# The second attention: last unit's scores in bank pairs, shorter lag, normalisation after the loop

**Profiler page.** How to read it: one execution, slowest core, us unless ns; L and a number is a source line. 1 busy time by engine, 2 the same in 40 slices (tenths; PEclk the granted TensorE clock), 3 DMA queues, 4 the chain that set the end, 5 groups by cost and what they waited for, 6 DMA issues and landing times. The chain is left out here.

```text
span 1445.2 us, 32822 instructions
## 1 busy us (share of the span) xinstructions
PE 1397.8 (97%) x13744; PEld 582.4 (40%) x13750; DVE 1193.2 (83%) x1612; ACT 1074.8 (74%) x1897; POOL 103.0 (7%) x230
## 2 busy tenths in 40 slices
PE   8999999999997999999999999999999999999987
PEld 4678779444453222223222222232222322222244
DVE  5666576456688999999999999999999999999026
ACT  3222122432575999999999999999999999999972
POOL 0000000100585000000000000000000000000010
PEclk9999999999997999999999999999999999999998
DMA  8523300210000000000000000000000000000000
GB/s 261 218 92 125 149 1 2 64 33 0 2 3 15 6 1 2 2 2 1 2 2 2 1 2 2 2 1 2 2 2 1 2 2 2 2 2 2 2 1 15
DMA packets 23902, 37.07 MB, mean 26 GB/s; under 512 B 4493, under 2 KB 21450, under 8 KB 22986
## 3 DMA queue, kind: packets, MB, share of 16 engines
q1 hardware_dynamic: 23754, 34.97, 7.0%
HBM read 34.44 MB, written 0.52 MB: 24 GB/s over the span
## 5 line engine op out<-in xcount | busy, mean ns | idle before, releaser
L1773 ACT ACTIVATE probs<-banks 128x512 f32<-128x512 f32 (+1 forms) x1632 | 876.4, 633 | 30.3 <-PE banks L1673 24.7
L1815 DVE TENSOR_REDUCE x_cmax<-banks 128x2 f32<-128x986 f32 x780 | 859.4, 1175 | 11.5 <-PE banks L1688 9.9
L1706 PE MATMUL banks<-probs,v_nat 128*9 128x256 f32 x6464 | 511.4, 383 | 2.9 <-ACT probs L1773 0.9
L1673 PE MATMUL banks<-x_qb,kT 64*128 64x512 bf16 (+1 forms) x1632 | 324.0, 379 | 3.7 <-ACT probs L1773 3.7
L1688 PE MATMUL banks<-kT,x_qa 64*128 64x493 bf16 x1560 | 300.6, 382 | 6.0 <-DVE x_cmax L1815 5.3
L1688 PEld LDWEIGHTS banks<-kT,x_qa 64*128 64x128 bf16 x1560 | 75.1, 93 | 338.5 <-DVE x_cmax L1815 264.3
L1673 PEld LDWEIGHTS banks<-x_qb,kT 64*128 64x128 bf16 (+1 forms) x1632 | 144.1, 94 | 99.8 <-ACT probs L1773 45.3
L1706 PEld LDWEIGHTS banks<-probs,v_nat 128*9 128x9 f32 x6464 | 96.9, 88 | 206.6 <-issue 180.9
L769 ACT ACTIVATE a_pr<-kT,a_nmax 128x6404 f32<-128x6404 f32 x8 | 45.1, 5641 | 134.6 <-DVE a_nmax L640 134.6
L698 DVE COPY kT<-banks 128x512 f32<-128x512 f32 (+1 forms) x104 | 69.0, 670 | 53.9 <-PE banks L501 53.8
L542 PE MATMUL banks<-kT,a_ctx 128*128 128x128 f32 (+1 forms) x816 | 109.8, 277 | 3.5 <-DVE kT L698 3.5
(11 more groups left out here) (278 smaller groups left out, 858.8 us busy)
## 6 DMA issues: line engine op xcount, KB each, us to landing
kT<-in_fside_1xSxS_dram SPq DMA_DIRECT2D x6, 3202.0 KB, 10.5
kT<-in_fside_1xSxS_dram SPq DMA_DIRECT2D x12, 512.0 KB, 5.2
a_ctx<-in_ctx_dram SPq DMA_DIRECT2D x12, 256.0 KB, 5.8
m_w<-in_L_ffn_w_gate_dram SPq DMA_DIRECT2D x15, 64.0 KB, 1.8
m_w<-in_L_ffn_w_up_dram SPq DMA_DIRECT2D x15, 64.0 KB, 2.0
m_w<-in_L_ffn_w_down_dram SPq DMA_DIRECT2D x15, 64.0 KB, 1.9
out_dram<-f_z SPq DMA_DIRECT2D x2, 256.0 KB, 2.3
x_sb<-in_x_dram SPq DMA_DIRECT2D x1, 384.0 KB, 7.0
```

Of the source, the lines that this page charges most:

```text
L1673: pe.matmul(bank[0:rows, :], kT[half, pair_of(u), kt * P:kt * P + rows], qb[half, u % 2, :], start=True, stop=True).then_inc(ring_ready, 1)
L1706: mm = pe.matmul(ps[ACC][at:at + HD + 1, first:first + n], vn[0:rows, kt, 2 * pair_of(u) + h, :], probs[0:rows, (u * KT + kt) % PB, h, fir ...
L1773: nc.scalar.activation(probs[0:rows, tile % PB, h, :], bank_of(item)[0:rows, :], ACT.Exp).then_inc(ring_done, 1)
L1815: nc.vector.tensor_reduce(cmax[:, u % 2, job // PIECES, job % PIECES, :], big[:, M_BANK + 2 * (n % 2):M_BANK + 2 * (n % 2) + 2, 0:PN], AX_ ...
```

**Old kernel.**

- time, median of 3 runs: 1446.15 us (1444.59 to 1454.59)
- profiled execution: its time, its span: 1446.94 us, 1445.2 us
- granted TensorE clock: 0.99
- busy: PE, DVE, ACT, POOL: 1397.8, 1193.2, 1074.8, 103.0 us
- stretch 1100 to 1158 us: PE, DVE, ACT busy: 57.55, 57.18, 56.25 of 58 us
- stretch 1345 to 1390 us: PE, DVE, ACT busy: 43.19, 0.43, 45.00 of 45 us
- `x_nmax` (L1822), 15 times: 261 ns each, starts from 518.4 to 1337.8 us
- exponential L1773, 128x512 f32: 633 ns each as recorded
- another ACT copy, L1354, 128x1024 bf16: 990 ns each as recorded
- POOL `x_sb` + `f_bo` (L1645), once: 2347 ns

**Task.**

```python
qh = (q @ Wq.T + bq).reshape(B, Nq, H, D).transpose(0, 2, 1, 3)     # 16 heads of 8
kh = (k @ Wk.T + bk).reshape(B, Nkv, H, D).transpose(0, 2, 1, 3)    # 6404 keys
vh = (v @ Wv.T + bv).reshape(B, Nkv, H, D).transpose(0, 2, 1, 3)
attn = softmax(einsum('bhqd,bhkd->bhqk', qh, kh) * D ** -0.5)
out = einsum('bhqk,bhkd->bhqd', attn, vh).transpose(0, 2, 1, 3).reshape(B, Nq, C)
return out @ Wo.T + bo
```

**Modification.** The scores lag the maxima by 4 slots in place of 7, and the turn of the queries comes 2 slots after a unit's maxima in place of 4. In a slot the maxima's products come before the turns. The output's turn moves from key tile 6 to 17, the other queries' turn from 10 to 32. DVE no longer divides inside the loop: POOL writes sums to `on` and totals to `total`, and DVE divides after the last maxima, in four calls. In the last unit two scores fill a pair of banks (three pairs in turn), and one exponential takes 1024 columns. POOL adds `bo` before the last two outputs' sums.

```diff
-    TURN_AT, SCORES_AT = 4, 7
+    TURN_AT, SCORES_AT = 2, 4
-    KEPT_AFTER, O_BEFORE, QA_BEFORE = 2, 6, 10
+    KEPT_AFTER, O_BEFORE, QA_BEFORE = 2, 17, 32
...
-                wait(pool, o_done, u)
-                nc.gpsimd.tensor_tensor(osum[:, :, :, :], o[:, :, 0, :, 0:HD + 1], o[:, :, 1, :, 0:HD + 1], ALU.add
-                                        ).then_inc(o_summed, 1)
+                link.add(nc.gpsimd.tensor_tensor(
+                    total[:, tiles_of(u), heads_of(u)].unsqueeze(3), o[:, :, 0, :, HD:HD + 1], o[:, :, 1, :, HD:HD + 1],
+                    ALU.add))
+                link.add(nc.gpsimd.tensor_tensor(on[:, tiles_of(u), heads_of(u), :], o[:, :, 0, :, 0:HD],
+                                                 o[:, :, 1, :, 0:HD], ALU.add))
+                link.sync()
+                pool.sem_inc(o_summed, 1)
...
-            for u in range(UNITS - 2, UNITS):
-                sum_output(u)
             pool.wait_ge(g["last"].loaded, 16 * g["last"].LOADS)
             nc.gpsimd.tensor_tensor(g["x"][:, :, :], g["x"][:, :, :],
                                     g["last"].bo[:, :, :].to_broadcast([P, ST, D]), ALU.add).then_inc(bo_added, 1)
+            for u in range(UNITS - 2, UNITS):
+                sum_output(u)
...
+            def free_pair(kt):
+                if kt < WIDE:
+                    pe.wait_ge(ring_done, WIDE_FROM)
+                    pe.wait_ge(piece_maxed, (UNITS - 1) * JOBS)
+                else:
+                    pe.wait_ge(ring_done, score_at(LAST, kt - WIDE, 1) + 1)
...
-                bank = free(item)
+                if u < LAST:
+                    bank = free(score_at(u, kt, h))
+                else:
+                    bank = ps[2 * (kt % WIDE) + h]
+                    if h == 0:
+                        free_pair(kt)
...
+                if mu < UNITS:
+                    for h in (1, 0):
+                        product(mu, job, h)
                 if scored and has_output(su) and kt == O_BEFORE:
                     turn_output(su - 1)
...
-                if mu < UNITS:
-                    for h in (1, 0):
-                        product(mu, job, h)
...
+            def exp_pair(kt):
+                rows, tile, first = tile_rows(kt), LAST * KT + kt, 2 * (kt % WIDE)
+                act.wait_ge(ring_ready, score_at(LAST, kt, 1) + 1)
+                behind, old = divmod(tile - PB, KT)
+                act.wait_ge(pv_done, behind * BATCHES + old // 2 + 1)
+                nc.scalar.activation(probs[0:rows, tile % PB, :, :], big[0:rows, first:first + 2, :],
+                                     ACT.Exp).then_inc(ring_done, 2)
...
-                    if job == OUTPUT_AT and u >= 3:
-                        outputs(u - 3)
...
-            for u in range(UNITS - 3, UNITS):
-                outputs(u)
+            outputs(HP, slice(0, QT), slice(0, HEADS))
+            outputs(UNITS - 2, slice(QT, ST), slice(0, heads_of(UNITS - 2).start))
+            for u in range(UNITS - 2, UNITS):
+                outputs(u + 1, tiles_of(u), heads_of(u))
```

More of the change, by code:

```diff
@@ L1541, in cross_attention_1 @@
         o = sb("x_o", [P, QT, 2, 2, 32])
-        osum = sb("x_osum", [P, QT, 2, HD + 1])
-        rtotal = sb("x_rtotal", [P, QT, 2])
+        total = sb("x_total", [P, ST, HEADS])
         ps, big = g["ps"], g["big"]
@@ L1565, in tiles_of, with heads_of @@
             return slice((u // HP) * QT, (u // HP + 1) * QT)
+        def heads_of(u):
+            return slice(2 * pair_of(u), 2 * pair_of(u) + 2)
         def has_output(u):
@@ L1595, in qb_at @@
             return score_at(u - 1, QB_BEFORE, 0) - 1 if u > 0 else 0
-        WIDE_FROM = ring_start(UNITS - 1)
-        WB = ACC
+        LAST, WIDE_FROM = UNITS - 1, ring_start(UNITS - 1)
+        WIDE, OUTPUT_BANK = 3, 6
         def bank_of(item):
-            return ps[item % SB] if item < WIDE_FROM else ps[(item - WIDE_FROM + WIDE_FROM % SB) % WB]
+            return ps[item % SB] if item < WIDE_FROM else ps[OUTPUT_BANK]
         @block.sync
@@ L1650, in free @@
             def free(item):
-                if item < WIDE_FROM + WB:
+                if item < WIDE_FROM:
                     wait(pe, ring_done, item - SB + 1)
-                    if item == WIDE_FROM:
-                        pe.wait_ge(piece_maxed, (UNITS - 1) * JOBS)
+                elif item == output_at(LAST):
+                    pe.wait_ge(ring_done, output_at(LAST - 1) + 1)
                 else:
-                    pe.wait_ge(ring_done, item - WB + 1)
+                    pe.wait_ge(piece_maxed, (UNITS - 1) * JOBS)
                 return bank_of(item)
+            def free_pair(kt):
+                if kt < WIDE:
+                    pe.wait_ge(ring_done, WIDE_FROM)
+                    pe.wait_ge(piece_maxed, (UNITS - 1) * JOBS)
+                else:
+                    pe.wait_ge(ring_done, score_at(LAST, kt - WIDE, 1) + 1)
             def turn_pair(u, bank, done):
@@ L1668, in score @@
                 rows, half = tile_rows(kt), slice(SLOT * h, SLOT * h + SLOT)
-                item = score_at(u, kt, h)
-                bank = free(item)
+                if u < LAST:
[4 more added lines that the diff above has]
+                        free_pair(kt)
                 if kt == 0 and h == 0:
@@ L1784, in _ @@
                         keep_queries(qb_at(u + 1), qb[:, (u + 1) % 2, :])
-                    for h in range(2):
-                        exp(u, kt, h)
+                    if u == LAST:
+                        exp_pair(kt)
+                    else:
+                        for h in range(2):
+                            exp(u, kt, h)
                     if has_output(u) and kt == KEPT_AFTER:
@@ L1794, in _, with outputs @@
             link = Link(dve, dve_step)
[L1796 to L1801, removed]
+            def outputs(units, tiles, heads):
+                dve.wait_ge(o_summed, units)
+                at, sums = total[:, tiles, heads], on[:, tiles, heads, :]
+                link(nc.vector.reciprocal(at, at))
+                nc.vector.tensor_tensor(sums, sums, at.unsqueeze(3).to_broadcast(list(sums.shape)), ALU.mult
+                                        ).then_inc(o_done, 1)
             nc.vector.tensor_reduce(nmax[:, :], g["cmax0"][:, :, :], AX_X, ALU.max, negate=True
@@ L1807, in _ @@
             nc.vector.memset(ps[ACC][:, :], 0.0).then_inc(acc_zeroed, 1)
-            OUTPUT_AT = SCORES_AT + O_BEFORE + 6
             for u in range(1, UNITS):
```

**Forecast.** DVE's maxima were taken to set the second attention's units, PE close behind, and ACT the last unit. Units 12, last unit 4, shorter lag 2 and end 2 sum to 20 us, 1426 us; predicted 1427 us, range 1419 to 1437.

**Effect.** The edit saved 0.6% of the run time.

The changed kernel takes 1438.14 us, median of 9 runs (1435.29 to 1439.81), against 1446.1 us: a ratio of 0.994, 95% interval 0.9927 to 0.9952, so 8 us less, where 19 us were forecast. The profiled execution took 1439.26 us, its span is 1437.6 us.

The account below looks back on a forecast made before the run.

Parts of the forecast that it names:

- counted 12 us there: Second attention's units: without division and most waits, 57.7 us a unit, 0.8 us less over about 14.5 units.
- PE needs some 57.2 us of its own: Units of the second attention: PE's own need, from which 57.7 us a unit was expected.
- the terms for DVE's reductions and `x_nmax`: DVE's unit: 52 reductions make 57.2 us at 1.10 us each; x_nmax with its waits about 0.35 us.
- three terms for the remaining 1.3 us: DVE's 58.5 us unit beyond reductions: x_nmax with waits about 0.35, division 0.5, waits behind PE's turns 0.46 and 0.19 us.
- if PE rather than DVE sets the units: Rival for the units: the waits stay and the kernel takes some 1433 us; no chance of its own given.
- Its turns come behind the products and further apart, so most of the waits should go: DVE's unit: most of its waits behind PE's turns, 0.46 and 0.19 us, should go.
- The division costs 0.5 us a unit: DVE's loop of maxima: the division moves the next reduction from 1126.92 to 1127.42, 0.5 us.
- The last unit: Bound by ACT at 0.96 us a key tile; paired exponentials make PE the limit, 0.09 us on 50 tiles, 4 us.
- The shorter lag: Before the last unit: three slots less save about 2 us once, the split of the maxima becoming the wait.
- The feared stalls at each of the 15 boundaries: Slower case: PE waits for POOL's split and ACT's copy, 1.7 us each, 25 us back, 1451 us; slower had chance 0.03.
- The end: Last division takes 2.1 us, probably beside POOL's 2.3 us addition; moving that ahead saves 1.5 to 2 us.

**Why the prediction went wrong.**

**The measured cause.** PE, and not DVE, sets the pace of the units (two heads by 512 queries each, 52 slots of PE) in the changed kernel. With part of PE's weighing left out, the kernel took 1424.41 us in place of 1438.14, and its unit fell from 58.27 to 57.29 us with the work of DVE and ACT unchanged. With each of DVE's reductions reading 8% fewer columns (1100 ns recorded in place of 1175), it took 1436.92 us and the unit stayed at 58.25. The prediction took DVE for the limit and counted 12 us there; 3.7 us came (14 units of 58.53 us became 58.27).

**The step that failed: "PE needs some 57.2 us of its own".** DVE's side of the sum was nearly right: freed of PE, a unit of the changed kernel takes 57.3 us, where the terms for DVE's reductions and `x_nmax` make 57.55. (The prediction's three terms for the remaining 1.3 us, 0.35 us, 0.5 and the two waits, add up to 1.5.) PE's side was too low by 1.1 us. An ordinary slot lasts 1.08 us from product to product, and 52 of them are 56.2 us. The 57.2 us leave 1.0 us a unit beside them; the prediction gives no working for it, and the recorded matmuls of the three turns (PE transposing outputs or queries) alone are 0.66 and twice 0.40 us. Measured from product to product, the output's turn adds 0.69 us and 0.16 in the slot behind it, the other queries' turn 0.48 and 0.12, the unit's own queries 0.47, and the passage between two units (a slot without a score, the weighing of the last key tile, a wait for ACT) 0.2 in all. Together that is 2.1 us instead of 1.0, so 58.3 us. Why the slot behind a turn is stretched is read from the code and the trace, and no run tested it: a turn takes a bank from the ring of three that the scores use, ACT has to copy it out (0.60 us) before a score may use it again, and the second score of that slot starts late, released by ACT.

The prediction had the case in a sentence ("if PE rather than DVE sets the units", 1433 us) and took the other one for its sum; busy times of 57.55 us for PE and 57.18 for DVE of 58 us were a hint that PE was the fuller one. 1433 us would have been too low as well: of the 5 us that are left, some 3 are lost at the end of the second attention, told below.

**"Its turns come behind the products and further apart, so most of the waits should go": wrong.** DVE's waits behind turns were 0.46 and 0.19 us and are 0.43 and 0.23. A turn delays the next product whether it stands ahead of a product or behind it, as PE has hardly a moment to spare. With the division's removal alone, the unit was 58.18 us; with turns and lag changed as well, 58.27: those two parts brought the units nothing.

**"The division costs 0.5 us a unit": right for DVE, not for the unit.** Its removal alone brought 1441.87 against 1446.2 us, and the unit fell by 0.35 us, about the time that PE had lost in the second half of a unit to a DVE slightly slower than itself (slots 1.09 us apart in place of 1.08). The rest brought the unit nothing.

**The last unit: direction right, size too large.** Forecast were 4 us, measured 3.2. The prediction put one exponential on a pair of banks at 0.84 us, from recorded durations (633 ns for 512 and 990 ns for 1024 columns), which would have left PE's 0.87 us as the limit. Measured are 0.917 us a key tile in place of 0.980 (by the scores that ACT releases), so ACT still is the limit, and 50 tiles gain 3.2 us. Paces have to be taken from paces: an exponential of 512 columns follows the last after 0.490 us, one of 1024 after 0.917, and the two widths give (0.917 - 0.490) / 512 = 0.83 ns a column and 0.06 us beside it. The Trainium skill states the same slope, 0.833 ns an element for every function ("ScalarE: Activation LUTs", "Step-by-step: what each stage is for"); this case's traces agree.

**The shorter lag: right.** About 2 us were forecast and 1.9 us came, and the wait named, POOL's split, is the one that the trace shows: 0.65 us of PE before the turn. Part of that wait is new: one step of the split takes 0.63 us beside DVE's division of 512 elements, which the change has put there, and 0.22 us in the kernel before. The feared stalls at each of the 15 boundaries did not come: a unit with maxima beside it shows no wait of PE for the split.

**The end: the cause right, the gain lost.** The last division ran beside POOL's addition of 2.35 us and took 2.12 us; with the addition earlier it takes 0.23. The changed kernel shows the same collision moved into the last unit, where DVE has nothing else to do: a division of 384 elements beside that addition takes 2.38 us, where the kernel with the division's removal alone does it in 0.56 us with POOL idle. The Trainium skill ("GPSIMD Engine Reference", "Key points") says that GpSimd shares its SBUF interfaces with VectorE and contends with DVE instructions that have two SBUF inputs; these rows agree. What the prediction did not see: 12 idle matmuls of PE, there to hold the clock, stand between the last turn and the next stage. They took 4.25 us and not 2.84, as the granted clock was lower (0.67 in that stretch), and from the last weighing to the next stage it became 0.9 us longer instead of 2 us shorter. With 4 idle matmuls the next stage started 2.1 us sooner after the last weighing, though the whole time, 1436.61 us, doesn't differ measurably from 1438.14.

**What stays open.** Why the granted clock fell in that stretch, after the same order of work that left it at 1.00 before, was not tried. So it is open how much of the 8.04 us at the end belongs to the change: with part of PE's weighing left out, and the end the same, the clock held, the idle matmuls took 2.84 us, and from the last weighing to the next stage it was 6.4 us, against 7.2 in the kernel before.

**What to carry to other kernels.**

When two engines are both busy for 98 or 99% of a stretch, work taken off one is worth at most the difference to the other: measure each engine's own need before summing gains. For PE, take it from product start to product start in slots of every kind, as a turn cost more here (0.85 us for the output's) than the length of its matmuls (0.66). Moving turns within a full engine's order gained nothing here; and a filler that is there to hold the clock can become the path when the work beside it gets shorter.

**What the hardware showed unexpectedly.**

The granted clock in the same stretch at the end of the second attention, with the same order of PE's work ahead of it (the last weighing, 0.79 us of idle time, four turns, then idle matmuls), differed between the profiled executions of three kernels, one of each. Stretches in time: length, busy us of PE, PEld, DVE, ACT and POOL, granted clock, DMA. Before:

```profile
1397.00:1400.50 3.50, 3.31 (x28) 3.15 (x28) 1.70 (x2) 0.60 (x1) 2.11 (x2) 1.00 0.02 5
```

After:

```profile
1389.00:1394.20 5.20, 4.94 (x28) 4.78 (x28) 0.43 (x2) 0.69 (x2) 0.49 (x2) 0.67 0.01 3
```

With the division's removal alone:

```profile
1395.00:1401.40 6.40, 6.20 (x28) 5.94 (x28) 2.49 (x2) 0.60 (x1) 2.84 (x3) 0.52 0.01 3
```

The 12 idle matmuls took 2.84, 4.25 and 5.32 us. At 0.52 nearly the whole stretch ran at the lower of the two levels, 1.2 GHz; a short idle time ahead of them, 0.79 us here, can thus be followed by either level. The code of the end doesn't decide it either: two more runs have the end of the changed kernel, and there the 12 took 2.84 us (with part of PE's weighing left out) and 4.21 us (with the shorter reductions). In the first of these the clock held here and fell later: it was 0.50 from 1401.0 to 1414.7 us, and the next stage took 46.8 us in place of 43.1.
